# Identity products in TensorE's waits: handover to the second attention, its last steps, routing and list stage

**Profile.** One profiled execution on the slowest core, in us unless ns is written; L12 is line 12 of the kernel. 1 busy time (PEld: TensorE's weight loads), 2 busy tenths in 40 slices (PEclk: granted clock), 3 DMA queues, 4 the chain that ended last, 5 costly groups with the idle time before them and its releaser, 6 DMA issues.

```text
span 522.0 us, 13730 instructions
## 1 busy us (share of the span) xinstructions
PE 418.8 (80%) x3931; PEld 339.0 (65%) x3931; DVE 333.3 (64%) x990; ACT 312.3 (60%) x914; POOL 206.2 (40%) x482
## 2 busy tenths in 40 slices
PE   0997999999999999999758898883578686868850
PEld 0565677777777777777537787772478686767850
DVE  4477688888888888888654878675433333333325
ACT  3586788888888888888666776220233333333333
POOL 0545355555555555554200000000336555556630
PEclk9999899999999999999978999875589897999985
DMA  6268111111111111110000000010011111111107
GB/s 166 60 219 334 32 40 40 32 38 40 40 30 40 40 40 31 40 40 0 2 1 0 2 2 0 1 64 17 16 30 42 42 42 35 42 41 43 40 31 242
DMA packets 21054, 26.63 MB, mean 51 GB/s; under 512 B 4736, under 2 KB 17984, under 8 KB 20512
## 3 DMA queue, kind: packets, MB, share of 16 engines
q1 hardware_dynamic: 18528, 21.13, 12.9%
q0 software_dynamic: 2496, 5.12, 3.3%
HBM read 21.59 MB, written 4.65 MB: 50 GB/s over the span
## 4 chain that ended last, share of the span: by engine, by line
PE 30%; another core or an unknown queue 6%; DVE 5%; ACT 5%; issue 3%; DMA 2%; ACTq 0%; POOL 0%; POOLq 0%; DVEq 0%; SPq 0%
PE PS L1074 10%; PE PS L944 4%; PE PS L974 3%; PE PS L1082 3%; PE PS L1066 2%; PE PS L1004 2%; PE PS L957 1%; PE PS L990 1%; PE PS L1038 1%; PE PS L1059 1%; PE PS L981 1%; ACT GC L525 1%; ACT SE L464 1%; ACT XGT L513 1%
## 5 line engine op out<-in xcount | busy, mean ns | idle before, releaser
L389 ACT ACTIVATE PR<-PS,nmax 128x257 f32<-128x257 f32 x256 | 117.9, 474 | 30.9 <-DVE nmax L586 30.4
L586 DVE TENSOR_REDUCE nmax<-PS 128x1 f32<-128x257 f32 x256 | 90.6, 416 | 25.7 <-PE PS L868 25.4
L875 PE MATMUL PS<-I,PR 128*128 128x128 f32 x512 | 66.4, 273 | 0.0
L339 POOL DMA_INDIRECT XG<-x_table,IDX x39 | 38.0, 975 | 61.9 <-DVE IDX L786 50.3
L1074 PE MATMUL PS<-XGT,GC 128*128 128x128 f32 x234 | 39.2, 309 | 28.4 <-ACT XGT L513 25.8
L875 PEld LDWEIGHTS PS<-I,PR 128*128 128x128 f32 x512 | 57.9, 141 | 0.3 <-issue 0.3
L350 POOL DMA_INDIRECT y_table<-YS,IDY x39 | 38.5, 986 | 45.3 <-DVE YS L797 39.2
L293 POOL TENSOR_TENSOR O<-OM 128x64 f32<-128x64 f32 x64 | 20.4, 319 | 88.2 <-DVE OM L609 88.2
L792 DVE TENSOR_TENSOR H<-PS,SG 128x384 f32<-128x384 f32 x39 | 21.7, 557 | 52.0 <-issue 20.0
L1074 PEld LDWEIGHTS PS<-XGT,GC 128*128 128x128 f32 x234 | 32.9, 212 | 33.2 <-ACT XGT L513 29.5
L389 ACT ACTIVATION_READ_ACCUMULATOR PR<-PS,nmax 128x1 f32 x256 | 52.0, 203 | 0.0
(11 more groups left out here) (191 smaller groups left out, 849.3 us busy)
## 6 DMA issues: line engine op xcount, KB each, us to landing
CR<-ctxT SPq DMA_DIRECT2D x64, 128.0 KB, 2.1
Y<-y_table SPq DMA_DIRECT2D x4, 512.0 KB, 4.9
GW<-w_gate SPq DMA_DIRECT2D x1, 1536.0 KB, 6.9
UW<-w_up SPq DMA_DIRECT2D x1, 1536.0 KB, 10.1
DW<-w_down SPq DMA_DIRECT2D x1, 1536.0 KB, 12.6
NAMES<-lanes SPq DMA_DIRECT2D x1, 1344.0 KB, 16.6
X<-x SPq DMA_DIRECT2D x4, 256.0 KB, 3.6
x_table<-xe SPq DMA_DIRECT2D x4, 256.0 KB, 2.4
```

The lines of the kernel that those rows point to most:

```text
L389: a.activation(PR[:, j % 2, gr, 0:S], src, ACT.Exp, bias=bias, accum_out=rsum[:, j % 2, gr:gr + 1]).then_inc(exped, 1)
L586: v.tensor_reduce(nmax[:, gr:gr + 1], bank[gr][:, 0:S], AX.X, ALU.max, negate=True).then_inc(max_ready, 1)
L875: ins = t.transpose(bank[4 + ch][:, 128 * gr:128 * gr + 128], PR[:, j % 2, gr, KC * ch:KC * ch + KC], I128[:, :])
```

**Starting point.**

| what | value |
|---|---|
| median of 3 runs | 521.39 us (517.17 to 521.87) |
| profiled execution | 524.1 us, of it the span of the trace 522.0 |
| TensorE busy | 418.8 us (80%), 3931 passes |
| VectorE busy | 333.3 us (64%) |
| ScalarE busy | 312.3 us (60%) |
| GpSimd busy | 206.2 us (40%) |
| mean granted TensorE clock | 0.919 |
| first attention, about | 13 to 257 us |
| second attention, about | 257 to 348 us |
| routing and lists, about | 348 to 376 us |
| experts, about | 376 to 506 us |

**Reference program.**

```python
def reference(x, ctx, ...):                      # x: 64 x 32 x 128, ctx: 64 x 257 x 128
    x = x + xattn(ctx, ctx, layernorm(x), Wv, Wk, Wq, Wo, bo)
    x = x + attn(layernorm(x), W_dkv, W_uk, W_uv, W_dq, W_uq, W_qr, W_kr, W_out, ...)
    x = x + ffn(layernorm(x), w_router, w_gate, w_up, w_down)
    return x

def ffn(x, ...):
    probs = softmax(x @ w_router.T)
    topw, topi = top_k(probs, 2)                 # two experts a token, weights made to sum to 1
    gate, up = silu(x @ w_gate[e].T), x @ w_up[e].T
    return sum over the two experts of topw * ((gate * up) @ w_down[e].T)
```

**Modification.** A helper, `keep_busy(n, bk)`, issues n products of the identity with itself into the first 128 columns of a PSUM bank. No semaphore is waited for or raised by them, and nothing reads what they write; the next real product of that bank starts afresh. They stand in eight places of TensorE's queue: 6 and 5 at n = -1, 3 and 2 at n = 7, 3 at n = 8, 10 behind the last `route`, 12 behind the counts, 12 behind the lists, 53 in all. The other engines' queues stay as they are.

```diff
+            def keep_busy(n, bk):
+                for m in range(n):
+                    t.matmul(bank[bk][:, 0:128], I128[:, :], I128[:, :], start=True, stop=True)
...
             for n in range(-2, PAIRS + 1):
+                if n == -1:
+                    keep_busy(6, 4)
+                if n == PAIRS - 1:
+                    keep_busy(3, 1)
                 if 0 <= n - 1:
                     turn_probs(n - 1)
...
                 if n == 1:
                     t.wait_ge(x1_ready, T)
+                if n == PAIRS - 1:
+                    keep_busy(2, 1)
                 if 0 <= n - 1:
                     weigh_compressed(n - 1)
...
                     turn_queries(n + 1, 0)
                     turn_keys(n + 1)
+                if n == -1:
+                    keep_busy(5, 5)
                 if n == PAIRS:
                     for m in range(3):
                         turn_rows_of(m)
+                    keep_busy(3, 0)
                 if 0 <= n - 1:
                     latent_out(n - 1)
...
             turn_rows_of(3)
             route(3)
+            keep_busy(10, 0)
...
             t.matmul(bank[5][:, 0:128], TOT[:, :], parts["tile_earlier"], start=False, stop=True).then_inc(c["placed"], 1)
+            keep_busy(12, 0)
             for q in range(N2):
...
                 ins.then_inc(c["down"], 1)
+            keep_busy(12, 0)
             t.wait_ge(c["step"], owner_steps)
```

**Estimate beforehand.** TensorE's clock, some 50 us at 1.2 GHz on the chain of waits, was taken as the bound. Terms 4.0 + 2.1 + 0 + 1.3 + 1.7 = 9.1 us, less 1.35, took 521.4 to 513.6 us; range 509.0 to 519.0.

**After the run.** Run time went down by 1.3%.

| | kernel before | changed kernel |
|---|---|---|
| median of four runs each, us | 521.63 (517.17 to 523.0) | 515.71 (512.86 to 516.74) |
| profiled execution, us | 524.1 | 516.74 |
| its span, us | 522.0 | 514.6 |
| its mean granted clock | 0.919 | 0.953 |

The ratio is 0.987, with a 95% interval from 0.983 to 0.992. That is faster by 1.0 to 1.6%, or 6.7 us in the middle (the medians lie 5.9 and 6.2 us apart); forecast were 7.75. Of the changed kernel 515.71 us were measured where 513.6 stood, inside the range. (Ratios are made of the undisturbed ones of the runs measured together, so they need not be the quotient of two medians.)

A forecast was written before the change was run, and what follows sets the result against it.

The forecast's parts named there:

- rival 1: Only handover and last steps gain, list and expert terms fall away: 516.7 us, chance 0.20.
- Cost of the fills: All eight fills fit their waits at 2.4 GHz; at 1.2 the last three overrun by 0.4, 0.4 and 0.7 us.
- Handover, 4.0: Before the second attention: L944 twice and L957 once return to upper-level pace, 4.0 us gained, ends 0 and 4.5.
- Last steps, 2.1: End of the second attention: scores L974 and output projection L1004 run faster, 2.1 us gained, between 1.58 and 2.52.
- Routing, 0: L1048 and L1051: 0.46 us gained with the clock up or 0.42 lost with it down, taken as 0.
- L1038 stays: Routing: L1038 keeps its time, as its products have 8 columns and no fill stands among them.
- Lists, 1.3: List stage: L1059 speeds up with the clock, 1.3 us gained, two thirds of at most 2.0; other end 0.
- three signs of being wrong: Clock falls at the handover despite the fill; L1059 keeps 0.15 us a pass at 2.4 GHz; later expert tiles drift back.
- Experts, 1.7: First two expert tiles run at the upper level, 1.7 us gained; ends 2.8 gained and 0.7 lost.
- The charge of 1.35: Half of the 2.7 us by which the profiled execution exceeded the median, taken off the summed gain.
- Rival 2: In all fills, products mostly of zeros don't hold the clock, nothing is gained: 521.4 us, chance 0.10.
- Rival 3: Last three fills overrun at the low clock and delay L1048, L1059, L1066 by 1.5 us: 522.9 us, chance 0.05.

The follow-up runs named there:

- e11: Changed kernel with all 53 products 8 columns wide instead of 128, profiled a second time; 522.47 us.
- e3: Changed kernel with only the routing, list and expert fills (10, 12 and 12 products) kept; 519.02 us, 0.995 of the kernel before.
- e2: Changed kernel with only the last-steps fills (3, 2 and 3 products) kept; 518.28 us, 0.998 of the kernel before.
- e12: The kernel before, unchanged, profiled once more; 524.41 us.
- e6: Changed kernel with 20 products instead of 12 in the fill ahead of the lists; 512.7 us, 0.989 of the kernel before.
- e5: The changed kernel as it is, run again in twelve runs; 512.56 us, 0.987 of the kernel before.
- e13: Changed kernel with 12 and 10 handover products, no list fill, two products ahead of each expert tile from the third; 519.69 us, 0.994 of the kernel before.
- e8: Changed kernel with 12 and 10 products at the handover and 20 ahead of the lists; 512.35 us, 0.988 of the kernel before.

**Why the prediction came out.**

**What bounds the kernel.** Right but for L1059. Where the clock no longer fell, the stage became shorter by what the chain of waits had shown; where products were added that left the clock as it was (the handover and the lists of e11), nothing was gained. That all of the 50 us at the lower level were on the chain, as rival 1 has it, is too much: in the longest of these stretches TensorE was busy for 18.55 us of 33.90, and L1059's 4.89 us don't change with the clock.

**Cost of the fills.** Right in the main. The full passes took 0.125 us at 2.4 GHz (1.50/12 at the handover) and 0.21 at 1.2 (4.27/20 in the routing), between 0.112 and 0.228 as taken from the earlier trace rows. The overrun of the routing's fill was 0.15 us, so that L1061 waited for the fill and not for VectorE, against what was to be seen; the gather stage became 0.11 longer, and 0.26 in e3.

**Handover, 4.0.** Measured 3.97, by the steps forecast: 2.19 and 2.21 for the projections, that is 1.94 and the 0.27 for a start after a wait, and 0.66 for the transposes. That this execution held the clock was in part luck: what the forecast had as a risk is real, and in three of five profiles with fills of this size the clock fell once, and 1.7 of the 4.0 were gone.

**Last steps, 2.1.** Measured 2.24. L977 of the last pair took 1.89 us, where 1.7 to 1.9 stood.

**Routing, 0.** Measured 0.69, and the fill there isn't its cause, as e2 shows. The step that failed is "L1038 stays": its products do run faster while the clock is up, as the timelines of TensorE show, first that of before and then that of the changed kernel:

```profile
347.73 3.94 PE L1038 MATMUL PS<-wrT,xeT 128*128 128x8 f32 x24
```

```profile
343.57 2.74 PE L1050 MATMUL PS<-wrT,xeT 128*128 128x8 f32 x24
```

And the clock stays up longer now: from the last L1007 at 342.58 the clock stays at 2.4 GHz for 4.5 us (the window from 342.6 to 347.0), where it had fallen 2.3 us behind the last L1004 (346.73 in the earlier trace rows, 349.10 in the earlier trace rows). The other profiles agree: the stage took 12.49 to 12.84 us where the clock fell 2.0 to 2.4 us behind the start of the last L1004 or L1007 (before, e3, e11, e12), and 11.72 to 12.09 where it fell 4 us or more behind it (the other ten). The length of this stretch was not tried by itself.

**Lists, 1.3.** This is the step that was wrong. L1073 gained nothing, since its pace is the same at both levels (e6). The bound of 0 had been named with this reason, and the forecast took two thirds of the upper bound because L1059 was "nearer to the clock-bound rows", which no row of before had shown. One of the three signs of being wrong, 0.15 us a pass at 2.4 GHz, came true. The 0.51 that the stage gained came from the products behind the routing's fill: L1064 starts 0.88 us behind L1061, where L1051 started 1.19 behind L1048, and takes 0.39 and not 0.59.

**Experts, 1.7.** Measured 2.37 in the changed kernel, 2.7 in e5, against the one profile of before; against the other (e12, 10.04 us for these tiles) it is 1.1 and 1.5. The fall that I expected between the fill and the gather did not come in time to matter: the fill ran almost all at 1.2 GHz, so it was as long as the wait, and the clock rose at its end (371.1). The tiles behind the first four did not drift back in this execution; whether they gained is lost in their spread.

**The sum.** 9.1 forecast, 9.67 measured: the errors of the lists (0.8 too much), the routing (0.7 too little) and the experts (0.7 too little) mostly cancelled. The measured gain is 6.7 us, though. The charge of 1.35 for the difference between executions was right in kind. In 29 runs of the kernel before, time and mean granted clock go against each other with a correlation of −0.87, 3.2 us for each 0.01 of clock; a long execution is mostly one that lost more to the clock, and the profiled one of before was longer than the median by 2.7 us. Its size was too small: 9.67 − 6.7 = 3.0. Where the other 1.6 us went isn't shown, since runs that are only timed have no stages. Candidates are the handover's fall (1.7 us in three profiles of five, 1.0 on the mean of them, by these few), the first tiles, where the second profile of before lost 1.2 us less, and the first attention, which differs by up to 5.8 us between profiles (257.21 to 263.01), by falls of the clock at 30 and 54 us that no fill stands near.

**The rivals.** Rival 1, that the lists and experts gain nothing, is right for L1073 and wrong for the experts. What stood against it, that ahead of L1059 the fill and the wait are close to equal in length, holds at 1.2 GHz alone (5.47 of 5.07 by the forecast's own sum); the fill ran at 2.4 GHz and left 2.70 us idle. The rule of the Trainium skill that stood beside it ("TensorE: Matmul & The Clock Gate", Part 1: The HAM clock gate; under 1% of a typical span) does not agree with the 1.0 to 1.6% measured here. Rival 2, that products mostly of zeros don't hold the clock, falls: with them it stayed up in the last steps in every profile, and at the handover in two profiles of five with 6 and 5 products (the others show one fall and not two) and in three of three with more. Its "being busy is not enough by itself" was right, as 34.0 us of e11 show. Rival 3, the overruns, cost 0.15 us in the routing and 0.11 ahead of the experts, not 1.5. e13 is where products in the queue do cost time, in another place.

**What to carry over.**

Where the clock row drops and the chain of waits goes through TensorE in the drop, products in the wait ahead are cheap, full-width ones are the safer choice (thin ones held the clock in one of the places and not in the others), and their worth can be read off the chain: the same group at the two levels of the clock, for each group that is waited for. Ask of each group whether it has been seen at both levels; one that was seen at only one (L1059 here) may have another limit, and is best counted as nothing until a window shows otherwise. Put such products only where the engine waits for something surely later than their end, and judge by the stages of several executions: one profiled execution of the thin products was 8 us shorter than the next one of the same kernel (spans of 512.5 and 520.5).

**What the runs showed that was not expected.**

The granted clock stayed at 1.2 GHz for 34.0 us in which TensorE was busy for 32.42, with products of 8 columns in its waits (e11). In the last steps of the same execution such products kept it at 2.4 GHz, and the stage took 61.48 us as with full ones.

32 bf16 passes of 128x78 took 4.85 to 4.91 us in every profile, 0.15 us a pass at either level of the clock (e6, e8).

The same instructions of the handover took 22.45 or 20.8 us, and the executions of one kernel lay 3 to 14 us apart (29 of the kernel before: 515.2 to 526.4); in the kernel before, most of this goes with the mean clock. With a clock of 1.00 over the whole expert stage, its tiles took 6.5 us longer (e13), so the clock alone is no measure of a kernel either.
